# Order tables of a fused attention kernel built from another set of durations and handover times

**Profile.** How to read it: one execution, slowest core, us unless ns; L and a number is a source line. 1 busy time by engine, 2 the same in 40 slices (tenths; PEclk the granted TensorE clock), 3 DMA queues, 4 the chain that set the end, 5 groups by cost and what they waited for, 6 DMA issues and landing times. The chain is left out here.

```text
span 1808.5 us, 29226 instructions
## 1 busy us (share of the span) xinstructions
PE 1581.4 (87%) x9790; PEld 1080.2 (60%) x9866; DVE 1018.6 (56%) x2083; ACT 945.9 (52%) x2807; POOL 249.0 (14%) x441
## 2 busy tenths in 40 slices
PE   7767378867999999968999999968999999889998
PEld 5555134345776575536776575546775575478886
DVE  3444476445667646355766646355766747265534
ACT  3533146645636645645545655646545654665643
POOL 2011000031110010141110010141110010141111
PEclk9887689988999999979999999979999999989999
DMA  6353700036400000036400000056200000020000
GB/s 201 145 210 80 133 2 2 2 114 124 81 2 8 7 8 13 20 123 120 76 7 2 7 13 7 20 149 124 46 8 2 7 13 7 23 79 1 7 7 12
DMA packets 63734, 91.00 MB, mean 50 GB/s; under 512 B 8533, under 2 KB 57738, under 8 KB 60730
## 3 DMA queue, kind: packets, MB, share of 16 engines
q1 hardware_dynamic: 63586, 89.08, 19.1%
HBM read 57.34 MB, written 31.65 MB: 49 GB/s over the span
## 5 line engine op out<-in xcount | busy, mean ns | idle before, releaser
L1292 DVE TENSOR_REDUCE mxp<-bank 128x1 f32<-128x512 f32 (+3 forms) x608 | 359.1, 656 | 94.3 <-PE bank L991 81.9
L1165 ACT ACTIVATE U<-bank 128x512 f32<-128x512 f32 (+3 forms) x768 | 324.2, 499 | 152.6 <-PE bank L1032 127.2
L1222 ACT ACTIVATE prob<-bank,neg 128x77 f32<-128x77 f32 x1024 | 243.9, 351 | 74.8 <-DVE neg L1342 72.6
L989 PE MATMUL bank<-KS,QS 128*128 128x512 bf16 (+3 forms) x740 | 196.8, 337 | 64.5 <-DMA KS<-scr_parts 46.1
L1029 PE MATMUL bank<-QS,KS 128*128 128x512 bf16 (+3 forms) x720 | 194.8, 329 | 11.7 <-DMA QS<-scr_mrow 4.2
L1285 DVE TENSOR_TENSOR cur<-bank,cur 128x256 f32<-128x256 f32 x128 | 54.1, 423 | 247.3 <-PE bank L1002 241.5
L1231 ACT COPY probT<-bank 128x512 f32<-128x512 f32 (+1 forms) x192 | 90.2, 529 | 189.0 <-PE bank L1093 188.7
L964 POOL TENSOR_SCALAR norms<-norms 128x1 f32<-128x1 f32 x120 | 28.2, 235 | 1041.8 <-DVE norms L1281 1041.2
L1045 PE MATMUL bank<-U,V 128*17 128x512 f32 (+3 forms) x1536 | 161.5, 494 | 4.2 <-ACT U L1165 2.3
L1342 DVE TENSOR_REDUCE neg<-bank 128x4 f32<-128x308 f32 x256 | 119.3, 474 | 77.3 <-PE bank L1002 76.3
L989 PEld LDWEIGHTS bank<-KS,QS 128*128 128x128 bf16 x768 | 76.2, 102 | 144.3 <-issue 70.5
(11 more groups left out here) (166 smaller groups left out, 2352.6 us busy)
## 6 DMA issues: line engine op xcount, KB each, us to landing
scr_parts<-U SPq DMA_DIRECT2D x32, 384.0 KB, 3.4
QS<-scr_parts SPq DMA_DIRECT2D x32, 256.0 KB, 6.0
KS<-scr_parts SPq DMA_DIRECT2D x32, 256.0 KB, 5.4
scr_VW<-c_VW SPq DMA_DIRECT2D x4, 1280.0 KB
VW<-scr_VW SPq DMA_DIRECT2D x4, 1280.0 KB, 11.8
scr_A<-c_A SPq DMA_DIRECT2D x4, 1232.0 KB
A<-scr_A SPq DMA_DIRECT2D x4, 1232.0 KB
QS<-scr_parts SPq DMA_DIRECT2D x32, 128.0 KB, 5.6
```

The source lines that it names most:

```text
L989: last = pe.matmul(o[:, c:c + w], QS[:, h, i * P:(i + 1) * P], KS[:, h, k0:k0 + w], start=True, stop=not diag)
L1165: act.activation(probs[:, t % 2, i, n0:HALF], o[:, n0:HALF], ACT.Exp).then_inc(free, 1)
L1222: last = act.activation(prob[k][:, h * M:(h + 1) * M], o[:, r * M:(r + 1) * M], ACT.Exp, bias=neg16[:, k, h:h + 1])
L1292: dve.reduce_max(mxp[:, part, hd:hd + per, tile], o[:, 0:per * w].rearrange("p (h n) -> p h n", h=per), AX.X).then_inc(free, 1)
```

**Timings so far.**

| what | before |
|---|---|
| device time, median of 3 | 1817.69 us |
| time of the profiled execution | 1810.2 us |
| its span | 1808.5 us |
| mean granted TensorE clock | 0.94 |
| TensorE busy | 1581.4 us (87%) |
| VectorE busy | 1018.6 us (56%) |
| ScalarE busy | 945.9 us (52%) |
| GpSimd busy | 249.0 us (14%) |

**Computes.**

```python
# layer 0
x = layernorm(tgt)                                            # LN1
tgt = tgt + causal_block_sparse_self_attention(x, keep)       # blocks of 64, router decides which are kept
x = layernorm(tgt)                                            # LN2
tgt = tgt + cross_attention(x, ctx)                           # 16 heads x 77 keys, softmax
x = layernorm(tgt)                                            # LN3
tgt = tgt + relu(x @ ff_w1.T + ff_b1) @ ff_w2.T + ff_b2       # d_ff 1024
# layer 1
q, k, v = tgt @ Wq + bq, ctx @ Wk + bk, ctx @ Wv + bv         # 16 heads of 64
out = softmax(mask(q @ k.T / 8)) @ v @ Wo + bo + tgt
out = layernorm(out) * ln_g + ln_b
```

**Modification.** No instruction is added, removed or altered in shape. Only numbers in the tables from which `tile_orders` makes the orders are others: the handover times between engines (`LAND`), the durations of most operations, and the landing times of some transfers. The core of the diff:

```diff
-LAND = {"pe": 0.3, "act": 0.18, "dve": 0.1, "pool": 0.15, "sp": 0.0}
+LAND = {"pe": 0.36, "act": 0.15, "dve": 0.12, "pool": 0.1, "sp": 0.0}
...
-        op("dve", name, t, 0, 1.05, ("dve", "N" + name, t - 1, 0), *after)
+        op("dve", name, t, 0, 0.56 if name == "LN1" else 1.02, ("dve", "N" + name, t - 1, 0), *after)
         op("pool", name, t, 0, 0.85, ("dve", name, t, 0))
-        op("dve", "N" + name, t, 0, 0.41, ("pool", name, t, 0), ("pe", reader, t - 1, 0))
+        op("dve", "N" + name, t, 0, 0.33, ("pool", name, t, 0), ("pe", reader, t - 1, 0))
...
-            op("dve", "MX" + k, t, c, 0.47, ("pe", "SC" + k, t, c))
-            op("act", "EX" + k, t, c, 0.87, ("dve", "MX" + k, t, c), ("act", "EX" + k, t, c - 1), *each("pe", "PT" + k, t - 1, 3))
+            op("dve", "MX" + k, t, c, 0.39, ("pe", "SC" + k, t, c))
+            op("act", "EX" + k, t, c, 0.83, ("dve", "MX" + k, t, c), ("act", "EX" + k, t, c - 1), *each("pe", "PT" + k, t - 1, 3))
...
-            op("dve", "MAX", g, m, 0.12 + per * w / 960, ("pe", "MAX", g, m), ("dve", "PARTS", before, 0))
-        op("dve", "PARTS", g, 0, 0.55, *each("dve", "MAX", g, NMT), ("pe", "ROWS", before, 0))
-        op("pe", "ROWS", g, 0, 0.1, ("dve", "PARTS", g, 0))
+            op("dve", "MAX", g, m, 0.067 + per * w / 960, ("pe", "MAX", g, m), ("dve", "PARTS", before, 0))
+        op("dve", "PARTS", g, 0, 0.65, *each("dve", "MAX", g, NMT), ("pe", "ROWS", before, 0))
+        op("pe", "ROWS", g, 0, 0.17, ("dve", "PARTS", g, 0))
         op("act", "ROWS", g, 0, 0.2, ("pe", "ROWS", g, 0), ("sp", "ROWS", before, 0))
-        op("sp", "ROWS", g, 0, 2.7, ("act", "ROWS", g, 0), lands=2.0)
+        op("sp", "ROWS", g, 0, 2.2, ("act", "ROWS", g, 0), lands=2.0)
...
-        turn("LT2", t, 0.8, [("pe", "CAQ", t - 1, 0)], ("dve", "NSAO", t, 0))
+        turn("LT2", t, 0.69, [("pe", "CAQ", t - 1, 0)], ("dve", "NSAO", t, 0))
...
-                op("act", "SCT", k, hd, 0.09 + n / 1200, ("pe", "SCT", k, hd), *prepared)
+                op("act", "SCT", k, hd, 0.055 + n / 1200, ("pe", "SCT", k, hd), *prepared)
...
-            op("pe", "PV", k, 0, 0.2 + n * 0.0017, *each("act", "SCT", k, G), ("pe", "PV", k - 1, 0), *fresh)
+            op("pe", "PV", k, 0, 0.125 + n * 0.00167, *each("act", "SCT", k, G), ("pe", "PV", k - 1, 0), *fresh)
...
-            op("sp", "LOAD", t, 0, 0.5, ("dve", "NLN1", t - 2, 0), lands=2.0)
+            op("sp", "LOAD", t, 0, 0.45, ("dve", "NLN1", t - 2, 0), lands=3.0)
...
-            op("act", "HI", hf, i, 0.56, (eng, "QKV", hf, i), ("sp", "SPILL", *two_before))
-            op("dve", "RE", hf, i, 0.72, ("act", "HI", hf, i))
-            op("act", "MI", hf, i, 0.56, ("dve", "RE", hf, i))
-            op("dve", "LO", hf, i, 0.68, ("act", "MI", hf, i))
-            op("sp", "SPILL", hf, i, 0.5, ("dve", "LO", hf, i), lands=2.5)
-            op("sp", "STACK", hf, i, 1.6, ("sp", "SPILL", hf, i), lands=2.5)
+            op("act", "HI", hf, i, 0.52, (eng, "QKV", hf, i), ("sp", "SPILL", *two_before))
+            op("dve", "RE", hf, i, 0.6, ("act", "HI", hf, i))
+            op("act", "MI", hf, i, 0.52, ("dve", "RE", hf, i))
+            op("dve", "LO", hf, i, 0.6, ("act", "MI", hf, i))
+            op("sp", "SPILL", hf, i, 0.4, ("dve", "LO", hf, i), lands=2.6)
+            op("sp", "STACK", hf, i, 2.55, ("sp", "SPILL", hf, i), lands=5.2)
```

More of the change, by code:

```diff
@@ L142, in cross @@
             op("pe", "PT" + k, t, i, 0.43 if i < 2 else 0.22, ("dve", "NM" + k, t, min(i, 1)), ("pe", "PT" + k, t, i - 1))
-            op("act", "PT" + k, t, i, 0.52 if i < 2 else 0.31, ("pe", "PT" + k, t, i))
+            op("act", "PT" + k, t, i, 0.48 if i < 2 else 0.28, ("pe", "PT" + k, t, i))
         packed = each("act", "PT" + k, t, 3)
         if k == "0":
-            op("pe", "PV0", t, 0, 1.65, ("sp", "LDV0", 0, 0), *packed)
-            op("act", "PV0", t, 0, 0.31, ("pe", "PV0", t, 0), ("pe", "CO0", t - 1, 0))
-            op("pe", "CO0", t, 0, 0.86, ("act", "PV0", t, 0))
+            op("pe", "PV0", t, 0, 1.67, ("sp", "LDV0", 0, 0), *packed)
+            op("act", "PV0", t, 0, 0.28, ("pe", "PV0", t, 0), ("pe", "CO0", t - 1, 0))
+            op("pe", "CO0", t, 0, 0.77, ("act", "PV0", t, 0))
             op("pool", "BO0", t, 0, 0.75, ("dve", "NSAO", t, 0))
@@ L151, in cross @@
         else:
-            op("pe", "CO1", t, 0, 4.28, ("sp", "LDW1", 0, 0), *packed)
+            op("pe", "CO1", t, 0, 4.21, ("sp", "LDW1", 0, 0), *packed)
             norm("CO1", t, None, ("pe", "CO1", t, 0))
@@ L177, in tile_ops @@
         pair = t // 2
-        turn("ATT", t, 0.31, [("pe", "SAO", t - 1, 0)])
-        op("pe", "SAO", t, 0, 0.86, ("act", "ATT", t, 0))
+        turn("ATT", t, 0.28, [("pe", "SAO", t - 1, 0)])
+        op("pe", "SAO", t, 0, 0.77, ("act", "ATT", t, 0))
         norm("SAO", t, "LT2", ("pe", "SAO", t, 0), ("pool", "XB", t, 0))
-        turn("LT2", t, 0.8, [("pe", "CAQ", t - 1, 0)], ("dve", "NSAO", t, 0))
-        op("pe", "CAQ", t, 0, 0.86, ("act", "LT2", t, 0))
-        op("act", "CAQ", t, 0, 0.6, ("pe", "CAQ", t, 0), *each("pe", "SC0", t - 1, BANKS))
+        turn("LT2", t, 0.69, [("pe", "CAQ", t - 1, 0)], ("dve", "NSAO", t, 0))
+        op("pe", "CAQ", t, 0, 0.89, ("act", "LT2", t, 0))
+        op("act", "CAQ", t, 0, 0.51, ("pe", "CAQ", t, 0), *each("pe", "SC0", t - 1, BANKS))
         cross("0", t, ("act", "CAQ", t, 0), 0.52, ("sp", "LDK0", 0, 0))
         op("pool", "BF2", t, 0, 0.75, ("dve", "NCO0", t, 0))
-        turn("LT3", t, 0.8, each("pe", "FF1", pair - 1, 4), ("dve", "NCO0", t, 0))
+        turn("LT3", t, 0.69, each("pe", "FF1", pair - 1, 4), ("dve", "NCO0", t, 0))
         if t % 2:
@@ L189, in tile_ops @@
                 op("pe", "FF1", pair, i, 1.71, ("act", "LT3", t - 1, 0), ("act", "LT3", t, 0))
-                op("act", "FF1", pair, i, 0.8, ("pe", "FF1", pair, i), ("pe", "FF2", t - 3, 0), ("pe", "FF2", t - 2, 0), ("pool", "MASK", 0, 0))
-        op("pe", "FF2", t, 0, 3.42, *each("act", "FF1", pair, 4))
+                op("act", "FF1", pair, i, 0.73, ("pe", "FF1", pair, i), ("pe", "FF2", t - 3, 0), ("pe", "FF2", t - 2, 0), ("pool", "MASK", 0, 0))
+        op("pe", "FF2", t, 0, 3.35, *each("act", "FF1", pair, 4))
         op("dve", "FF2", t, 0, 0.42, ("pe", "FF2", t, 0), ("pool", "BF2", t, 0))
-        turn("XT4", t, 0.31, each("pe", "SC1", t - 1, BANKS), ("dve", "FF2", t, 0))
-        cross("1", t, ("act", "XT4", t, 0), 1.16, ("sp", "LDA1", 0, 0), ("pool", "MASK", 0, 0))
+        turn("XT4", t, 0.28, each("pe", "SC1", t - 1, BANKS), ("dve", "FF2", t, 0))
+        cross("1", t, ("act", "XT4", t, 0), 1.15, ("sp", "LDA1", 0, 0), ("pool", "MASK", 0, 0))
         op("pool", "FIN", t, 0, 1.45, ("dve", "NCO1", t, 0))
-        op("sp", "STORE", t, 0, 0.5, ("pool", "FIN", t, 0), ("sp", "LDX", t - 2, 0), lands=2.5)
+        op("sp", "STORE", t, 0, 0.45, ("pool", "FIN", t, 0), ("sp", "LDX", t - 2, 0), lands=2.5)
         if heads:
@@ L208, in tile_ops @@
                 prepared = {0: [*each("act", "QKV", 1, 8)[4:], ("dve", "LO", 1, 3)], 1: [("sp", "SPILL", 1, 3)]}.get(k, [("pe", "PV", k - 2, 0)])
-                op("act", "SCT", k, hd, 0.09 + n / 1200, ("pe", "SCT", k, hd), *prepared)
+                op("act", "SCT", k, hd, 0.055 + n / 1200, ("pe", "SCT", k, hd), *prepared)
             fresh = [("act", "OEV", w - O_BANKS, 0)] if j == 0 else []
-            op("pe", "PV", k, 0, 0.2 + n * 0.0017, *each("act", "SCT", k, G), ("pe", "PV", k - 1, 0), *fresh)
+            op("pe", "PV", k, 0, 0.125 + n * 0.00167, *each("act", "SCT", k, G), ("pe", "PV", k - 1, 0), *fresh)
             if s in HALF_END:
-                op("act", "OEV", w, 0, 0.52, ("pe", "PV", k, 0), ("pe", "OUT", w - 1, 0), ("dve", "NLN1", TT - 1, 0))
-                op("pe", "OUT", w, 0, 0.43, ("act", "OEV", w, 0))
-                op("dve", "OUT", w, 0, 0.67, ("pe", "OUT", w, 0), *[("pe", "ATT", hf * 4 + i, 0) for i in range(4)])
+                op("act", "OEV", w, 0, 0.48, ("pe", "PV", k, 0), ("pe", "OUT", w - 1, 0), ("dve", "NLN1", TT - 1, 0))
+                op("pe", "OUT", w, 0, 0.39, ("act", "OEV", w, 0))
+                op("dve", "OUT", w, 0, 0.72, ("pe", "OUT", w, 0), *[("pe", "ATT", hf * 4 + i, 0) for i in range(4)])
         if post:
@@ L220, in tile_ops @@
         if post:
-            op("sp", "LOAD", t, 0, 0.5, ("dve", "NLN1", t - 2, 0), lands=2.0)
+            op("sp", "LOAD", t, 0, 0.45, ("dve", "NLN1", t - 2, 0), lands=3.0)
             norm("LN1", t, "LT1", ("sp", "LOAD", t, 0))
-        turn("LT1", t, 0.8, each("pe", "QKV", hf - 1, 8), ("dve", "NLN1", t, 0))
+        turn("LT1", t, 0.69, each("pe", "QKV", hf - 1, 8), ("dve", "NLN1", t, 0))
         for i in range(8 if t % 4 == 3 else 0):
@@ L226, in tile_ops @@
             if i >= 4:
-                op("act", "QKV", hf, i, 0.31, ("pe", "QKV", hf, i))
+                op("act", "QKV", hf, i, 0.3, ("pe", "QKV", hf, i))
                 continue
```

**Effect.** The kernel now needs 3.0% less time.

The kernel took 1762.92 us (median of four runs, 1761.03 to 1765.94) against 1818.86 us for the kernel before, run beside it: 55.9 us less, a ratio of 0.9696 (95% interval 0.9676 to 0.9715). It is clearly faster, by far more than was forecast.

What follows compares the result with a forecast made beforehand. The prediction took TensorE's idle time at each loop region's start as what an order could change: 1817.7 - 11 (KS wait filled) + 3 (given back at region ends) = 1809.7, taken as 1809 us, range 1790 to 1828.

Steps and rivals of the forecast that it cites:

- only TensorE's idle time and clock can change: Whole kernel: the instructions stay the same, so only TensorE's idle time, and with it the clock, can change.
- a loop region's idle time sits at its start, in two pieces worth counting: Start of each loop region: 5.8 us crossing, which no order removes, and 6.8 us of TensorE waiting for KS.
- 3.65 of the 6.8 us at KS would be filled, 11 us in three regions: Wait for KS: STACK set 3.65 us later in the table lets post work fill that much, 11 us over three loop regions.
- 1 us a region would be given back at the end: End of each loop region: work moved forward leaves heads alone with ScalarE nearly full, costing 1 us each, 3 us together.
- the slower result that was feared: Mid-region: TensorE waits for ScalarE or VectorE results, 5 us a loop region, 3 last, ending at 1831 us; slower: 0.24.
- the small corrections: Small handover corrections in the table, with LOAD set 0.95 us later: worth about 1 us either way.

**Why the prediction was wrong.**

**The main cause.** The kernel became 55.9 us faster (1818.9 to 1762.9) because the new tables order the same work better in one part of each loop region, the front part, from the region's start to the first score step of the self-attention (the first product of L1029; the products of L989, which need KS first, only serve the row maxima and come before it). That part took 171.6, 167.9 and 166.8 us before and 157.8, 152.0 and 153.3 after, 43.2 of the 47.1 us between the two profiled executions, with the same work (in the second region 790 and 789 weight loads on TensorE, and 279 and 279 instructions on ScalarE). TensorE idled 33.3 us less there over the three regions and was busy 9.9 us less. Everything behind the first score step kept its length within 2.0 us a region.

**That only TensorE's idle time and clock can change** was right. The busy time ahead of the first score step in the second loop region fell from 142.1 to 136.9 us while the granted clock of that part rose from 0.93 to 0.96. The clock has the two levels 1.2 and 2.4 GHz, so the time at the lower one was about 2 x 0.07 x 167.9 = 24 us and became 2 x 0.04 x 152.0 = 12 us, and half of the 12 us, about 6, is an estimate of what the slow clock gave back if TensorE was busy in all of it, near the 5.1 measured. In the third region (0.92 to 0.95) the busy time fell by 4.7 us, and in the first, where the clock stayed at 0.91, it stayed too (143.7 and 143.6 us). The Trainium skill, "TensorE: Matmul & The Clock Gate", section "HAM oscillation — how this bites in real kernels", works the cost out in the same way, as the slow time x (1 - 1.2/2.4); these rows agree.

**That a loop region's idle time sits at its start, in two pieces worth counting,** was wrong in the counting. The prediction took one crossing of 5.8 us and one wait of 6.8 us for KS, the stacked operand of the first products of L989, which the STACK transfers bring. Ahead of the first score step that region idled 25.8 us in all. These are TensorE's largest waits there in the kernel before; they add up to 27.6 us, somewhat more than the idle time, and 15.1 of them are neither of those two:

```profile
PE bank L989 <- DMA KS<-scr_parts: 6.8, 1, 6.8
PE bank L997 <- issue: 5.7, 1, 5.7
PE bank L997 <- DVE xn_LN L1336: 5.1, 2, 4.4
PE bank L1002 <- ACT probT L1231: 3.4, 1, 3.4
PE bank L1002 <- ACT prob L1222: 3.2, 2, 2.7
PE bank L989 <- DVE cur L1285: 2.0, 1, 2.0
PE bank L989 <- ACT prob L1222: 1.4, 1, 1.4
```

A better order can shorten any of them, while the sum allowed for one. After the change this part idled 15.1 us: the waits for KS, for probT and for cur were gone, those for the exponentials (prob) fell from 4.6 to 2.0 us, and those for the first layer norm rose from 5.1 to 7.2.

**That 3.65 of the 6.8 us at KS would be filled, 11 us in three regions,** named a wait that did vanish in the whole change, but not the cause. It was gone altogether, not by 3.65 us. The prediction took 6.8 us in each of three regions, 20.4; the trace has 18.5 in all. With the new STACK entry alone the kernel took 1787.3 us, 28.1 less, more than those waits hold. With the new LOAD entry alone it took 1784.4 us, 31.0 less, with 16.2 us of them left. And with only the durations of the computing engines and the handover times new they were gone, yet the kernel gained only 12.9 us. The wait for KS and the time of the kernel go different ways. Over the three loop regions, before and with LOAD alone:

```profile
PE bank L989 <- DMA KS<-scr_parts: 18.5, 3, 6.8
...
PE bank L989 <- DMA KS<-scr_parts: 16.2, 3, 6.0
```

What that wait does beside idling can be seen in the kernel before. TensorE's timeline:

```profile
838.26 0.29 PE L989 MATMUL bank<-KS,QS 128*128 128x128 bf16 x1 [6.80 <-DMA KS<-scr_parts]
...
839.73 2.02 PE L1073 MATMUL bank<-x2T,wcq 128*128 128x128 f32 x8
841.54 0.63 PE L997 MATMUL bank<-ident,xn_LN 128*128 128x128 f32 x2
...
844.18 3.24 PE L1002 MATMUL bank<-U,wqkv 128*128 128x512 f32 x7 [0.55 <-ACT prob L1222]
```

and VectorE's, where the last normalised tile of the next sequence is made:

```profile
835.51 0.41 DVE L1336 TENSOR_SCALAR xn_LN<-U,norms 128x256 f32<-128x256 f32 x1
```

The tile was ready at 835.9 us and was transposed at 841.5, since it stood behind the waiting product until 838.3 and then behind the work ordered between the two. The Trainium skill, "Perfetto Trace Analysis", section "Tensor Engine Instruction (MATMUL, LD_WEIGHTS)", says that TensorE's queue has a limited reorder and can pull weight loads ahead of matmuls in flight; these rows agree, as no matmul passed the waiting one. The projections of the second half of that sequence (the last row of TensorE's) began right after, 66 us after the region's start. After the change they began at 51 us, and the first product with KS (L989), which had stood ahead of them, came behind them, at 101.5 us in place of 60.2:

```profile
814.00 2.38 PE L1002 MATMUL bank<-U,wqkv 128*128 128x512 f32 x5 [0.82 <-ACT U L1146]
...
864.37 0.22 PE L989 MATMUL bank<-KS,QS 128*128 128x128 bf16 x1
```

So scores did come later and other work filled the gap, as predicted, but by 41 us and not by 3.65. The 5.6 us by which the tile was held up are only part of the 15 by which the second half moved. Cut in two at the start of those projections, the front part of the second loop region shows what each run changed in it (us; the third region agrees within 3 us):

| what is new in the tables | kernel | waits for KS, three regions | to the second half's projections | from there to the first score step |
|---|---|---|---|---|
| nothing | 1815.4 to 1818.9 | 18.5 | 66.1 | 101.8 |
| everything | 1762.9 | 0 | 51.1 | 100.9 |
| the five transfer entries | 1787.8 | 0 | 50.5 | 109.5 |
| STACK alone | 1787.3 | 0 | 51.3 | 109.5 |
| LOAD alone | 1784.4 | 16.2 | 58.6 | 98.6 |
| durations and handover times alone | 1805.5 | 0 | 53.6 | 112.5 |

An early second half was not enough by itself: with STACK alone and with the durations alone half or more of what was won ahead of it was lost behind it, LOAD alone shortened both lengths, the first by half as much as the whole change, and only the whole change has the second half at 51 us with no loss behind it. Why the second length grew in the other runs is open.

**That 1 us a region would be given back at the end,** where ScalarE is nearly full, did not happen: from the first score step to the region's end it took 235.0, 235.0 and 232.9 us before and 234.2, 234.4 and 230.9 after. So the slower result that was feared, 5 us a region from new waits in mid-region, did not come about either.

**That LOAD, the transfer that brings a tile of the next sequence, later by 0.95 us in the table, and the small corrections are worth about 1 us either way** is the step that failed, together with a gain that was sought in one wait only. LOAD alone gave 31.0 us, the durations and handover times alone 12.9. The size of a correction did not tell the size of its effect here: the order is built by always placing next the operation that could start earliest, so one choice that falls otherwise changes what follows, and 0.95 us in one entry shortened the front part of the second region by 10.7 us. The effects do not add either: STACK alone 28.1, LOAD alone 31.0, both with the three other transfers 30.6; transfers 30.6 and the rest 12.9, all of it 55.9.

**Whether it was a lucky draw.** Partly, as far as one draw tells. A fixed noise of at most 1% on the new durations cost 16.4 us (1779.3 us); with the same noise on the old ones the kernel took 1816.0 us against 1818.4, which can't be told from no change. So some 39 us of the 55.9 stayed under this noise, and about 16 hung on this particular order. One draw each gives a first idea of the scale of chance, not its spread, and the draw on the old durations kept the waits for KS (18.3 us in all), so it tried an order close to the old one. The two transfer entries did come nearer to the trace of the kernel before: in the second region's front part STACK's transfers of 256 KB landed 5.5 and 5.9 us (medians) after their issue, where the table had 2.5 and now has 5.2, and LOAD's 3.3 us, with 2.0 and now 3.0. That numbers near the traced ones give better orders fits the runs, but it is not shown: no run has a table made equally wrong in the other direction, and that tables altered at other places would gain as much is not ruled out. Which choice of the order LOAD's entry turns is open too.

**What to carry to other kernels.**

Where an order is computed from a table, bound what a change of the table can gain by the idle and slow-clock time of the stretch whose order can change, in all its small waits, and not by the one wait that the changed entry names. Cut the trace at a milestone that both orders share, and count weight loads on either side: equal counts show at once where the same work takes less time. Before crediting one entry, run it alone and run the whole table with 1% of noise, since here two entries gave about 30 us each, and about 30 together with three others, and some 16 us hung on one particular order.

**What was not expected of the hardware.**

Nothing in how an engine works. In the second region's front part the eight SPILL transfers of 384 KB landed 3.2 us (median) after their issue in the kernel before and 4.8 us after the change. The new order issues them within 39 us in place of 54, and the DMA engines' share in that part rose from 0.38 to 0.42; that this is why they land later was not tested. The kernel was faster all the same.
